# Causal row maxima from 64-row halves with two heads across the partitions, and a range guard by the smallest row maximum

**Trace summary.** The page is one execution under the profiler, slowest core; times in us unless marked ns, Lnnn a source line. Parts: engine busy times, 40 slices in busy tenths (PEclk is TensorE's granted clock), DMA queues, the critical chain, the costliest instruction groups (busy, mean ns, idle before and its releaser), DMA issues. The chain is left out here.

```text
span 1391.5 us, 35284 instructions
## 1 busy us (share of the span) xinstructions
PE 1231.8 (89%) x11395; PEld 811.6 (58%) x11395; DVE 947.0 (68%) x2971; ACT 850.3 (61%) x1565; POOL 529.4 (38%) x822
## 2 busy tenths in 40 slices
PE   4698889898858999999888898999899997999998
PEld 2466666666645777777544443444444443767876
DVE  2688988988754874577777656566666675677444
ACT  3377677776533344444577887889878785433543
POOL 5365666656520050411333433443332331022344
PEclk9799999999968999999999999999999998999999
DMA  5423223233104022111435654545534441001332
GB/s 131 111 55 85 73 63 90 55 81 90 49 1 139 1 77 82 50 36 46 124 104 136 160 148 110 137 135 137 137 102 122 128 119 43 1 26 44 99 113 84
DMA packets 100140, 122.58 MB, mean 88 GB/s; under 512 B 13580, under 2 KB 78372, under 8 KB 97706
## 3 DMA queue, kind: packets, MB, share of 16 engines
q1 hardware_dynamic: 96938, 114.67, 30.6%
q0 software_dynamic: 3072, 6.30, 1.5%
HBM read 81.99 MB, written 38.80 MB: 87 GB/s over the span
## 5 line engine op out<-in xcount | busy, mean ns | idle before, releaser
L1460 ACT ACTIVATE e_buf<-ps_q 128x1024 f32<-128x1024 f32 x192 | 197.0, 1026 | 63.9 <-PE ps_q L2187 63.3
L2200 PE MATMUL ps_o<-e_buf,v_st 128*32 128x256 f32 x3072 | 212.0, 395 | 5.1 <-POOL v_st L1070 4.2
L1460 ACT ACTIVATE e_buf<-ps_k 128x1024 f32<-128x1024 f32 x192 | 196.9, 1025 | 8.1 <-PE ps_k L2187 7.9
L2047 PEld LDWEIGHTS ps_o<-w,e_buf 128*128 128x128 f32 x1280 | 151.1, 192 | 13.1 <-issue 12.0
L2047 PE MATMUL ps_o<-w,e_buf 128*128 128x128 f32 x1280 | 157.2, 276 | 0.0
L2625 DVE TENSOR_REDUCE mx<-ps_q 128x3 f32<-128x384 f32 x256 | 130.6, 549 | 27.7 <-PE ps_q L1750 27.4
L1281 ACT ACTIVATE e_buf<-ps_k 128x768 f32<-128x768 f32 x128 | 103.3, 807 | 54.5 <-PE ps_k L1761 52.9
L2200 PEld LDWEIGHTS ps_o<-e_buf,v_st 128*32 128x32 f32 x3072 | 81.8, 111 | 77.5 <-issue 41.2
L930 POOL TENSOR_SCALAR_AFFINE_SELECT e_buf<-e_buf 128x512 f32<-128x512 f32 x128 | 85.0, 664 | 88.9 <-ACT e_buf L1281 82.7
L1376 ACT ACTIVATE e_buf<-ps_q,b_t 128x512 f32<-128x512 f32 x80 | 54.6, 685 | 91.8 <-PE ps_q L2039 88.1
L2187 PE MATMUL ps_q<-q_st,k_st 64*128 64x256 bf16 x768 | 76.8, 279 | 23.8 <-DMA q_st<-scr_q 18.7
(11 more groups left out here) (399 smaller groups left out, 2904.7 us busy)
## 6 DMA issues: line engine op xcount, KB each, us to landing
k_st<-scr_x SPq DMA_DIRECT2D x96, 256.0 KB
q_st<-scr_q SPq DMA_DIRECT2D x192, 96.0 KB
scr_q<-parts SPq DMA_DIRECT2D x64, 192.0 KB, 2.1
q_st<-scr_q SPq DMA_DIRECT2D x16, 576.0 KB
k_st<-scr_k SPq DMA_DIRECT2D x48, 192.0 KB
q_st<-scr_q SPq DMA_DIRECT2D x96, 64.0 KB
slots_in<-heads_out SPq DMA_DIRECT2D x3, 1536.0 KB
slots_out<-heads_out SPq DMA_DIRECT2D x18, 256.0 KB, 2.2
```

Source lines behind the costliest of these rows:

```text
L1460: act.activation(e_buf[g % 2][:, hp * 2 % HG:hp * 2 % HG + 2, :], (ps_q, ps_k)[hp % 2][:, :, :], ACT.Exp).then_inc(sem("fast_exp"), 1)
L2047: last = mm(ps_o[:, e % 2, t * P:(t + 1) * P], h_sb[e % 2][:, f, t * P:(t + 1) * P], w2[:, e * NF + f, :], start=f == 0, stop=f == NF - 1)
L2200: last = mm(ps_o[at:at + VW, p, low:low + T], v_st[p][:, kt, h, :], e_buf[g % 2][:, j, kt * T:(kt + 1) * T], start=g == 0 and kt == 0, sto ...
```

**Starting point.**

| | before |
|---|---|
| median of 3 runs | 1389.14 us |
| profiled execution, own time | 1393.26 us |
| its span | 1391.5 us |
| mean granted TensorE clock | 0.964 |
| PE busy over the span | 1231.8 us (89%) |
| DVE busy | 947.0 us (68%) |
| ACT busy | 850.3 us (61%) |
| POOL busy | 529.4 us (38%) |
| first to last row maximum (256 reductions) | 55.6 to 394.9 us |

**Computes.**

```python
x = x + 0.5 * _L0_ffn_ref(_layernorm(x), ...)
x = x + _L0_attn_ref(_layernorm(x), w_qkv, w_proj)
...
def _custom_softmax(a):
    a = jnp.clip(a, -100.0, 100.0)
    m = jnp.max(a, axis=-1, keepdims=True)
    e = jnp.exp(a - m)
    p = e / (jnp.sum(e, axis=-1, keepdims=True) + 1e-06)
    p = p + 1e-08
    return p / jnp.sum(p, axis=-1, keepdims=True)
attn = jnp.einsum('bhqd,bhkd->bhqk', q, k) * scale
attn = jnp.where(causal, attn, -jnp.inf)
attn = _custom_softmax(attn)
out = jnp.einsum('bhqk,bhkd->bhqd', attn, v)
```

**Modification.** The row scores are cut into halves of 64 rows. Rows of half j see (j + 1) x 64 keys. Two heads (hp and hp + 8) lie on partitions 0 to 63 and 64 to 127, and the four halves go to two banks: halves 3 and 0 to one, halves 1 and 2 to the other, 320 columns each. One masking matmul of 128 columns serves the two diagonal blocks of a bank. The maxima of a row are combined by three reductions at the end of the round. As the maxima then lie by halves, their exponentials are brought to token order by four matmuls into a free column of the bank of values. The guard by squared lengths goes; in its place stands a minimum over the row maxima.

```diff
+RH = P // 2
+SEGS = 5
+        HALVES = (((3, 4), ((0, 3), (4, 0))), ((1, 4), ((0, 1), (2, 2))))
...
             def row_scores(n, p, half, hp):
-                for u in range(2):
-                    h, o = head(hp, u), ps_q[:, u, :]
-                    pe.wait_ge(sem("row_max"), n * H + hp * 2 + u + 1)
-                    mm(o[:, P:3 * P], ident_b[:, :], mask_q[:, :], start=True, stop=False, skip_group_check=True)
-                    mm(o[:, 0:2 * P], q[0:ROWS_P1, h, P:2 * P], k[0:ROWS_P1, h, :], start=False, stop=False,
-                    mm(o[:, 2 * P:3 * P], q[0:ROWS_P1, h, 0:P], k[0:ROWS_P1, h, 0:P], start=False,
-                       stop=True, skip_group_check=True).then_inc(sem("row_scores"), 1)
+                for bank, (own, rows_of) in enumerate(HALVES):
+                    pe.wait_ge(sem("row_max"), n * H + hp * 2 + bank + 1)
+                    o = ps_q[:, bank, 0:SEGS * RH].rearrange("p (s k) -> p s k", k=RH)
+                    mm(o[:, own[0]:own[1] + 1:own[1] - own[0], :], ident_b[:, :], mask_d[:, :, :], start=True, stop=False,
+                    for at, j in rows_of:
+                        for u in range(2):
+                            h = hp + u * HP
+                            last = mm(ps_q[u * RH:u * RH + RH, bank, at * RH:(at + j + 1) * RH],
+                                      q[0:ROWS_P1, h, j * RH:(j + 1) * RH], k[0:ROWS_P1, h, 0:(j + 1) * RH],
+                                      start=False, stop=True, tile_position=(0, u * RH), skip_group_check=True)
+                    last.then_inc(sem("row_scores"), 1)
...
             def causal_back(b):
+                pe.wait_ge(sem("max_exps"), b + 1)
                 sums_t()
+                for s in range(2):
+                    for u in range(2):
+                        last = mm(BACK_HEADS[s * RH:s * RH + RH, :, u * HP:(u + 1) * HP, HD + 1],
+                                  ident[:, u * RH:u * RH + RH], emax[:, :, s, :], start=False, stop=True,
+                                  tile_position=(0, s * RH), skip_group_check=True)
+                last.then_inc(sem("fast_o_t"), 1)
...
-            def squared_lengths(f):
-                mm(ps_o[0:H, 1, :], head_sum[:, :], squares[:, :], start=True, stop=True).then_inc(sem("qk_lengths"), 1)
...
             # ScalarE, per round
-                act.activation(squares[:, :], qk32[:, :, :].rearrange("p s t -> p (s t)"), ACT.Square)\
                 causal_exps(n, 0)
                 if before:
                     evacuate_heads(n - 1)
+                    max_exps(n - 1)
                 if first:
                     ffn_tokens(mix1(n + 3), norm1(n + 3), 0)
-                if before:
-                    max_exps(n - 1)
...
             # VectorE
-                red(qk_max[:, f, :], ps_o[0:H, 1, :].rearrange("p (s t) -> p s t", s=2), AX.X, ALU.max)\
...
-                    red(mx[:, h, :], ps_q[:, u, 0:3 * P].rearrange("p (c k) -> p c k", c=3), AX.X, ALU.max)\
+                    red(mx[:, hp, bank, :], ps_q[:, bank, 0:SEGS * RH].rearrange("p (s k) -> p s k", k=RH), AX.X, ALU.max)\
...
             def all_maxima(n):
-                tt(rmax[:, 1, :], mx[:, :, 0], mx[:, :, 1], ALU.max)
-                red(top[:, bass.ds(n, 1)], mx[:, :, :].rearrange("p h c -> p (h c)"), AX.X, ALU.max)
-                dve.tensor_copy(rmax[:, 0, :], mx[:, :, 2]).then_inc(sem("row_maxima"), 1)
+                for bank, (own, rows_of) in enumerate(HALVES):
+                    for at, j in rows_of:
+                        if j:
+                            red(rmax[:, j // 2, j % 2, :], mx[:, :, bank, at:at + j + 1], AX.X, ALU.max)
+                red(top[:, bass.ds(n, 1)], mx[:, :, :, :].rearrange("p h b c -> p (h b c)"), AX.X, ALU.max)
+                dve.tensor_copy(rmax[:, 0, 0, :], mx[:, :, 0, SEGS - 1]).then_inc(sem("row_maxima"), 1)
...
             def causal_weights(b):
-                dve.wait_ge(sem("max_exps"), b + 1)
+                dve.wait_ge(sem("row_maxima"), b + 1)
+                red(bottom[:, bass.ds(b, 1)], rmax[:, :, :, :].rearrange("p t s h -> p (t s h)"), AX.X, ALU.min)
-                s(stt(s_u[:, :, :], emax[:, :, :], DEN_EPS, s_sum[:, :, :], ALU.mult, ALU.add))
+                s(stt(s_u[:, :, :], BACK_HEADS[:, :, :, HD + 1], DEN_EPS, s_sum[:, :, :], ALU.mult, ALU.add))
```

More of the change, by code:

```diff
@@ L44 @@
 MASKED = -1.0e30
-MAX_SAFE, CLIP_SAFE, V_SAFE = 55.0, 80.0, 60.0
+MAX_SAFE, V_SAFE = 55.0, 60.0
 SHIFT = 18.0
@@ L160, in macaron_kernel @@
         mask_q = sb("mask_q", [P, 2 * P], BF16)
+        mask_d = sb("mask_d", [P, 2, RH], BF16)
         mask_k = sb("mask_k", [P, 2 * P], BF16)
@@ L182, in macaron_kernel @@
         vs = sb("vs", [P, 3, H, HD])
-        mx = sb("mx", [P, H, 3])
-        rmax = sb("rmax", [P, NT, H])
-        emax = sb("emax", [P, NT, H])
+        mx = sb("mx", [P, HP, 2, SEGS])
+        rmax = sb("rmax", [P, NT, 2, HP])
+        emax = sb("emax", [P, NT, 2, HP])
         low_behind = sb("low_behind", [P, NT])
-        qk_max = sb("qk_max", [H, B, 2])
-        qk_bound = sb("qk_bound", [H, B])
         top = sb("top", [P, B])
+        bottom = sb("bottom", [P, B])
         safe = sb("safe", [P, 4])
@@ L192, in macaron_kernel @@
         behind = sb("behind", [P, P])
-        head_sum = sb("head_sum", [P, H], BF16)
         st_k = sb("st_k", [P, GT, 6])
@@ L201, in macaron_kernel @@
         cen = sb("cen", [P, GT, H, HD])
-        squares = sb("squares", [P, 2 * T], BF16)
         sqr = sb("sqr", [P, GT, H, HD])
@@ L343, in macaron_kernel @@
         LOTS = {}
-        CONSTS = 42
-        MASK_CONSTS = CONSTS - HD
+        CONSTS = 37
+        MASK_CONSTS = CONSTS - 4
         FIRST_CONSTS = 3
@@ L824, in _ @@
             const(pool.memset(blank, 0.0))
-            for t in (ident_b, mask_q, mask_k, sel_l, k_const, head_sum):
+            for t in (ident_b, mask_q, mask_k, sel_l, k_const):
                 const(pool.memset(t[:, :], 0.0))
@@ L851, in masks, with half_masks @@
                 assert done[0] == MASK_CONSTS
-            def head_sums():
-                for d in range(HD):
-                    select(head_sum[:, :], ALU.not_equal, 1.0, -d * H, [[-1, H]], 1)
+            def half_masks():
+                for u in range(2):
+                    at = slice(u * RH, u * RH + RH)
+                    for i in range(2):
+                        const(pool.tensor_copy(mask_d[at, i, :], mask_q[at, at]))
                 assert done[0] == CONSTS
@@ L972, in _ @@
             mix_add(mix1(0), 0)
-            head_sums()
+            half_masks()
             mix_square(mix1(1))
@@ L1266, in causal_parts @@
                 copy(parts[:, :, 0, :], qk32[:, :, :]).then_inc(sem("part_hi"), 1)
-                act.activation(squares[:, :], qk32[:, :, :].rearrange("p s t -> p (s t)"), ACT.Square)\
-                    .then_inc(sem("qk_squares"), 1)
             def causal_values(f):
@@ L1290, in max_exps @@
                 act.wait_ge(sem("row_maxima"), n + 1)
-                act.activation(emax[:, :, :], rmax[:, :, :], ACT.Exp, bias=SHIFT).then_inc(sem("max_exps"), 1)
+                act.activation(emax[:, :, :, :], rmax[:, :, :, :], ACT.Exp, bias=SHIFT).then_inc(sem("max_exps"), 1)
             def value_sums(n):
@@ L1787, in sums_t @@
                         last = tr(BACK[:, i * P:(i + 1) * P], o_sb[:, r, t * P:(t + 1) * P])
-                last.then_inc(sem("fast_o_t"), 1)
+                return last
             def causal_back(b):
@@ L1829, in causal_round @@
                             causal_values(b, 1 - p, NGV - 1)
-                        if within(n, 1, B - 2):
-                            squared_lengths(n + 1)
                         if first:
@@ L1845, in causal_round @@
                         if second:
-                            if within(n, 0, B - 2):
-                                pe.wait_ge(sem("qk_longest"), n + 2)
-                            else:
+                            if within(n, 3, B):
                                 pe.wait_ge(sem("F_gated"), mix2(n - 3) + 1)
@@ L2209, in back_tokens @@
                 pe.wait_ge(sem("fast_o_read"), n + B + 1)
-                sums_t()
+                sums_t().then_inc(sem("fast_o_t"), 1)
             def back_out(b):
@@ L2363, in _ @@
             pe.wait_ge(sem("consts"), CONSTS)
-            squared_lengths(0)
             ffn_hidden(mix1(2), 2)
@@ L2376, in _ @@
             values_front(1)
-            squared_lengths(1)
             pe.wait_ge(sem("setup_vector"), 2)
@@ L2609, in causal_front @@
                     .then_inc(sem("values_ready"), 1)
-            def longest(f):
-                dve.wait_ge(sem("qk_lengths"), f + 1)
-                hold()
-                red(qk_max[:, f, :], ps_o[0:H, 1, :].rearrange("p (s t) -> p s t", s=2), AX.X, ALU.max)\
-                    .then_inc(sem("qk_longest"), 1)
             def row_maxima(n, hp):
@@ L2620, in row_maxima @@
                     dve.wait_ge(sem("row_maxima"), n)
-                for u in range(2):
```

(13 more changed lines are left out.)

**After the run.** Change in run time: +1.1%.

| | before | after |
|---|---|---|
| median | 1389.17 us (10 runs) | 1403.14 us (10 runs, 1399.16 to 1413.96) |
| ratio to before | | 1.0112, 95% interval 1.0079 to 1.0144 |
| profiled execution, own time / span | 1393.26 / 1391.5 us | 1396.51 / 1394.8 us |
| PE busy | 1231.8 us (89%) | 1257.5 us (90%) |
| DVE busy | 947.0 us (68%) | 927.8 us (67%) |

What follows compares the result with a forecast made beforehand. VectorE and TensorE were taken to bound the causal rounds in turn; VectorE's net 1.3 us a round (20 us over sixteen), mostly less the maximum's 0.68 us, was counted as 0.7 us, 11 us: 1378 us, range 1367 to 1389 us.

Steps and rivals of the forecast that it cites:

- VectorE would lose 1.3 us a round: VectorE in the sixteen causal rounds: shorter reductions save 1.05 us, the dropped maximum 0.68 us, new small reductions cost 0.45 us.
- A shorter VectorE queue would shorten the round: Causal rounds: VectorE and TensorE wait for each other in turn, so less VectorE work gains 0.7 us a round, 11 us.
- The longer chain: Ahead of the batch before's sums: evacuation, now exponentials and four more matmuls, turns most of the maximum's 0.68 us into waiting.
- TensorE would be a little relieved: Row scores on TensorE: ten matmuls a pair replace six, but those of the two partition halves should overlap.
- The way to the other side: Row scores: 64-column tiles don't overlap, TensorE gains about 1 us a round; slower by 8 us, 1397 us; chance of slower 0.10.
- The example that was taken for the overlap: Value products' column tiles: 3072 matmuls of 395 ns each fill only 212 us, so the score tiles should overlap likewise.

**Why the prediction was wrong.**

The main cause of the slowdown is the change between tile shapes on TensorE: about 0.10 us for each change between matmuls over the whole array and matmuls on 64-column tiles, four changes a head pair, where the kernel before makes none in its row scores. With the masking matmuls alone turned into 64-column tiles, which leaves two changes, the kernel took 1377.12 us, where the changed kernel took 1403.14 us and the kernel before 1388 to 1389 us. With 64-column masks put into the kernel before, and nothing else, it took 1420.79 us. A second cost, some 9 us, is the way of the exponentials to token order: without it the changed kernel took 1394.50 us.

Point by point:

- VectorE would lose 1.3 us a round. Right: its busy time fell by 19.2 us over the run (947.0 to 927.8), 1.2 us in each of 16 rounds, and the reduction of 320 columns took 484 ns, as estimated.
- A shorter VectorE queue would shorten the round, by 0.7 us once the longer chain is paid. It would have, had TensorE not grown: with the masks as tiles a regular round of the causal attention fell from 21.6 to 20.8 us, and fifteen rounds, between the first and the last of the copies that close them, from 322.1 to 316.0 us. In the changed kernel VectorE only waits longer for scores (54.5 us ahead of its reductions instead of 27.7).
- The longer chain from the evacuation over the exponentials of the maxima to the sums of the denominator would eat most of the gain from the missing maximum, 0.6 us a round or some 10 us. Right, and about in size: VectorE waits for those matmuls ahead of the sums 14 times, 12.2 us in all, where sixteen maxima of 0.68 us are 10.9 us, and without the four matmuls and their wait the changed kernel took some 9 us less.
- TensorE would be a little relieved, since the matmuls of the two partition halves overlap. This is the step that failed. They do overlap: with masks of the same shape around them, four score matmuls with 640 columns together were followed after 0.15 us, against 0.27 us one behind the other. But a head pair's scores took 0.83 us instead of 0.56. The sum had only columns and overlap in it and no term for what lies between two shapes. Four changes at 0.105 us are 0.42 us. The columns that no longer follow one another save part of that: 640 a bank before, 448 after, at 0.11 us for 256 columns 0.16 us a pair. The difference, 0.26 us, is close to the growth seen, 0.27 us, eight times a round 2.2 us.
- The way to the other side was named as TensorE setting the pace, 1397 us, but with the wrong mechanism (no overlap). The outcome came, the mechanism didn't.

The example that was taken for the overlap, the value products on 32-column tiles, misled in one point: they run eight and more in a row, so that their two changes are shared by many matmuls. The score matmuls run four in a row between two masks. The evidence for it was weak too: that 3072 matmuls of 395 ns fill only 212 us would prove an overlap of tiles only if whole-array matmuls didn't show the same, and they do. This row of the page before has 1280 of them at 276 ns, together 353 us, in 157.2 us:

```profile
L2047 PE MATMUL ps_o<-w,e_buf 128*128 128x128 f32 x1280 | 157.2, 276 | 0.0
```

Why 2.2 us more for the scores on TensorE made only 0.65 us a round: before, VectorE held TensorE up for a part of each round, and VectorE's own queue became 1.2 us shorter. In four regular rounds at full clock, from each of the two traces, TensorE's busy time rose from 19.2 to 21.0 us a round and its idle time fell from 2.4 to 1.2 us, so about two thirds of the growth filled idle time and only the remainder lengthened the round.

The forecast had no term for TensorE's clock either. From 95 to 350 us the profiled execution of the kernel before, with TensorE 90% busy, has no stretch at half clock. The changed kernel (95% busy) has three there, without the exponentials' way also three, and the kernel before with 64-column masks (94%) four; with the masks of the changed kernel as tiles and with the new guard alone there is one each. A round into which one fell took 1 to 2 us more. One profiled execution for each kernel doesn't show that the changes of shape bring them about.

The Trainium skill, "TensorEngine Tiling (Array Packing)", section "Key Properties", says that changing the tiling mode, and not merely the tile, drains TensorE. The traces here agree, with a gap and a late weight load at each change of shape, and give the price, 0.10 to 0.12 us a change. The same section says that different tiles can load weights and multiply in parallel, and the 0.15 us of the four score matmuls agrees with that too.

What the minimum as guard brought by itself is small but clear of the noise: put alone into the kernel before, in place of the guard by squared lengths, it gave 1382.95 us, 5 to 6 us less.

What stays open: the unevenness of the changed rounds (22.0 and 22.5 us in turn), and why the executions of the changed kernel have a lower mean granted clock (0.949 to 0.965) than those of the kernel before (0.959 to 0.972), weren't followed up.

**What to carry to other kernels.**

Count the changes of tile shape in TensorE's order, not only columns and instructions: a small whole-array matmul between tiled ones costs about 0.2 us in changes, four times its own 0.05 us, and giving it the shape of its neighbours, even as two matmuls, paid at once here (1377.12 us instead of 1403.14). When two engines share the pace, price the other's new order too before counting a gain on one. A tile trick that works elsewhere in a kernel is shown to work only for runs of tiles as long as there. And read overlap on TensorE from the starts of its matmuls: the sum of their durations exceeds the busy time for whole-array matmuls too.

**What the runs showed of the hardware.**

- A change between whole-array and 64-column matmuls cost 0.10 us from whole to tile and 0.12 us from tile to whole at the granted clock 1.00, by starts in the traces; the weight load of the new shape began 0.15 us after the start of a 128-column matmul of the old one, where loads of the same shape start together with a matmul.
- A contraction over 128 rows and one over 73 rows on the same 64 columns followed each other without such a gap: the masks over 128 rows were followed after 0.06 to 0.07 us by scores over 73 rows.
- A VectorE maximum over 320 columns of PSUM in five groups took 484 ns, and over 384 columns in three groups 549 ns: 1.0 ns for each further column.
